# Window attention and four experts: values stored element-major, packed probabilities, and both norms applied on ScalarE

### What is the reference?

```python
# attention, on y = (x - mean) / sqrt(var + 1e-6), rolled by -3 in both image axes
q, k, v = split(y @ w_qkv.T)                       # each in windows of 49 tokens, 12 heads x 32
dots = q @ k.T * 32 ** -0.5 + pos_emb[rel] + mask  # 49 x 49 for each window and head
out  = softmax(dots) @ v
x = x + roll(out @ w_out.T + b_out, +3)
# experts, on t = (x - mean) / sqrt(var + 1e-5)
p = softmax(t @ gate_w + gate_b); keep the top 2 of 4; p /= sum(p) + 1e-9
h = gelu(t @ w1[e] + b1[e])                        # 96 -> 384
x = x + sum_e p[e] * (h @ w2[e] + b2[e])           # 384 -> 96
```

### What was edited?

- `v` is laid out `[2, D, PAIRS, HP]` per partition (odd/even head, element, pair, head pair) instead of `[PAIRS, 2, HP, 2*D]`; the columns of the values' weights are permuted on the host to match. ScalarE's copy writes runs of 6 elements. The zero halves are in `vd` alone now, so a values' transfer carries half the bytes, in one run of 3072 bytes for each partition. `vd` has 98 partitions in place of 128, and the 64 elements that one load takes from a partition lie 24 floats (96 bytes) apart.
- `kd` has the head outside the chunk, so that its writes are one run for each partition.
- `prob` is packed, 49 columns a head instead of 64; its transposes have 98 output partitions.
- Both norms are applied by ScalarE as `rs * x + shift`, with `shift = -mean * rs` from two more small GpSimd operations.
- Every engine's order, the ring, and the order of SyncE's transfers are new.

```diff
-RING = (("up8", 0), ("q0", 3), ("k1", 3), ("down1", 0), ("k2", 3), ("out", 1), ("up9", 0), ("down2", 0), ("q1", 3),
+RING = (("up7", 0), ("up8", 0), ("q0", 3), ("k2", 3), ("out", 1), ("v0", 3), ("q1", 3), ("q2", 3), ("up9", 0),
...
-        kd = sb("kd", [128, CHUNKS, HC, T])
-        v = sb("v", [128, PAIRS, 2, HP, 2 * D])
-        vd = sb("vd", [128, NW, HP, 2 * D])
-        prob = [sb(f"prob{n}", [128, HEADS, SLOT]) for n in range(PAIRS)]
-        probT = [sb(f"probT{n}", [128, HP, 2, N]) for n in range(2)]
+        kd = sb("kd", [128, HC, CHUNKS, T])
+        v = sb("v", [128, 2, D, PAIRS, HP])
+        vd = sb("vd", [2 * N, 2, 2, D, PAIRS, HP])
+        prob = [sb(f"prob{n}", [128, HEADS, N]) for n in range(PAIRS)]
+        probT = [sb(f"probT{n}", [2 * N, HP, 2, N]) for n in range(2)]
...
             def spread_values():
                 for odd in range(2):
                     for w2 in range(2):
-                        sp.dma_start(vd[SLOT * odd:SLOT * odd + N, w2:NW:2, :, :],
-                                     v[SLOT * w2:SLOT * w2 + N, :, odd, :, :]).then_inc(vd_done, 16)
+                        sp.dma_start(vd[N * odd:N * odd + N, w2, odd, :, :, :].rearrange("p d n h -> p (d n h)"),
+                                     v[SLOT * w2:SLOT * w2 + N, odd, :, :, :].rearrange(
+                                         "p d n h -> p (d n h)")).then_inc(vd_done, 16)
...
 # SyncE
             def turn(d):
-                if valid(d + 2):
-                    value_blocks(d + 2)
-                    load_residual(d + 2)
+                if valid(d + 3):
+                    key_blocks(d + 3)
+                    load_residual(d + 3)
                 if valid(d + 4):
                     load_x(d + 4)
-                if valid(d + 3):
-                    key_blocks(d + 3)
                 if valid(d):
                     store(d)
+                if valid(d + 3):
+                    value_blocks(d + 3)
...
-                        ins = nc.tensor.matmul(o[r, h // 2, w2, :, :], vd[:, 2 * p + w2, h, :],
+                        ins = nc.tensor.matmul(o[r, h // 2, w2, :, :], vd[:, w2, :, :, p, h].rearrange("p o d -> p (o d)"),
                                                probT[p % 2][:, h, w2, :], start=True, stop=True)
...
 # TensorE's turn, new order in full
+  ffn_up(d, 7..8); turn_probs(d+2, 0); scores(d+2, 3); queries(d+3, 0); keys(d+3, 2); out_project(d+1);
+  values(d+3, 0); queries(d+3, 1); turn_probs(d+2, 1); attend(d+2, 0); queries(d+3, 2); ffn_up(d, 9);
+  ffn_down(d, 1); ffn_up(d, 10); scores(d+3, 0); values(d+3, 1); ffn_up(d, 11); ffn_down(d, 2);
+  second_norm(d+1); ffn_down(d, 3); scores(d+3, 1); ffn_up(d+1, 0..2); turn_probs(d+2, 2); attend(d+2, 1);
+  values(d+3, 2); ffn_up(d+1, 3..4); scores(d+3, 2); ffn_up(d+1, 5); values(d+3, 3); first_norm(d+4);
+  turn_probs(d+2, 3); attend(d+2, 2); gate_scores(d+1); ffn_down(d+1, 0); keys(d+4, 0..1); attend(d+2, 3);
+  ffn_up(d+1, 6)
...
+            def normalise(dst, src, rs, shift, ready, done, s):
+                act.wait_ge(ready, s + 1)
+                for t in range(TILES):
+                    ins = nc.scalar.activation(dst[:, t, :], src[:, t, :], ACT.Identity, bias=shift[:, t:t + 1],
+                                               scale=rs[:, t:t + 1])
+                ins.then_inc(done, 1)
...
 # ScalarE's turn, new order in full
+  exponentials(d+2, 2); query_copy(d+3, 2); gelu(d, 9); down_copy(d, 1); gelu(d, 10); second_normalise(d+1);
+  values_copy(d+3, 1); gelu(d, 11); exponentials(d+2, 3); tT_copy(d+1); down_copy(d, 2); probT_copy(d+2, 1);
+  exponentials(d+3, 0); down_copy(d, 3); gelu(d+1, 0..2); first_normalise(d+4); values_copy(d+3, 2);
+  gelu(d+1, 3..4); probT_copy(d+2, 2); gelu(d+1, 5); values_copy(d+3, 3); xT_copy(d+4); exponentials(d+3, 1);
+  probT_copy(d+2, 3); gate_exponentials(d+1); down_copy(d+1, 0); key_copy(d+4, 0..1); gelu(d+1, 6..8);
+  query_copy(d+4, 0); probT_copy(d+3, 0); key_copy(d+4, 2); values_copy(d+4, 0); query_copy(d+4, 1)
...
-            def normalise(dst, src, mv, rs, rstd, done, s):
-                dve.wait_ge(rstd, s + 1)
-                for t in range(TILES):
-                    ins = nc.vector.tensor_scalar(dst[:, t, :], src[:, t, :], mv[:, t, 0:1], rs[:, t:t + 1],
-                                                  ALU.subtract, ALU.mult)
-                ins.then_inc(done, 1)
...
 # GpSimd, root()
+                pool.wait_ge(rstd, s + 1)
+                nc.gpsimd.tensor_tensor(shift[:, :], mv[:, :, 0], rs[:, :], ALU.mult).then_inc(scaled, 1)
+                pool.wait_ge(scaled, s + 1)
+                nc.gpsimd.tensor_tensor(shift[:, :], zero[:, :], shift[:, :], ALU.subtract).then_inc(ready, 1)
```

More of the change, by code:

```diff
@@ L62 @@
 CONSTS, WEIGHTS = 6 + 2 * WS, 9
-CLEARED_DVE, CLEARED_POOL = 11, 7
+CLEARED_DVE, CLEARED_POOL = 7, 6
 RING_BANKS = 3
-RING = (("up8", 0), ("q0", 3), ("k1", 3), ("down1", 0), ("k2", 3), ("out", 1), ("up9", 0), ("down2", 0), ("q1", 3),
-        ("q2", 3), ("v0", 3), ("up10", 0), ("up11", 0), ("v1", 3), ("v2", 3), ("T2", 1), ("v3", 3), ("down3", 0),
-        ("up0", 1), ("up1", 1), ("up2", 1), ("T1", 4), ("gate", 1), ("down0", 1), ("up3", 1), ("up4", 1), ("up5",
-        1), ("up6", 1), ("k0", 4), ("up7", 1))
+RING = (("up7", 0), ("up8", 0), ("q0", 3), ("k2", 3), ("out", 1), ("v0", 3), ("q1", 3), ("q2", 3), ("up9", 0),
[3 rows of a table added]
 DEPTH = 4
@@ L131, in metaformer_block @@
         bias = sb("bias", [128, 4, N])
+        zero = sb("zero", [LANES, TILES])
         minus_half = sb("minus_half", [LANES, TILES])
@@ L144, in metaformer_block @@
         rs1, rs2 = sb("rs1", [LANES, TILES]), sb("rs2", [LANES, TILES])
+        shift1, shift2 = sb("shift1", [LANES, TILES]), sb("shift2", [LANES, TILES])
         xhat = sb("xhat", [LANES, TILES, C])
@@ L192, in metaformer_block @@
         rstd1 = sem("rstd1")
+        scaled1 = sem("scaled1")
+        shifted1 = sem("shifted1")
         xhat_done = sem("xhat_done")
@@ L228, in metaformer_block @@
         rstd2 = sem("rstd2")
+        scaled2 = sem("scaled2")
+        shifted2 = sem("shifted2")
         that_done = sem("that_done")
@@ L281, in spread_keys @@
                     r = slice(h * D, h * D + D)
-                    sp.dma_start(kd[r, :, h, :], k[r, :, :]).then_inc(kd_done, 16)
+                    sp.dma_start(kd[r, h, :, :], k[r, :, :]).then_inc(kd_done, 16)
             def spread_values():
@@ L407, in values @@
                 pe.wait_ge(xT_done, s + 1)
-                wv = [w[:, 2 * HEADS * D:].rearrange("p (h o d) -> p o h d", o=2, d=D) for w in wqkv_hl]
+                wv = [w[:, 2 * HEADS * D:] for w in wqkv_hl]
                 for a, b in ((0, 0), (0, 1), (1, 0)):
@@ L426, in scores @@
                         o = ps_s[c // 2][SLOT * w2:SLOT * w2 + SLOT, (c % 2) * HC * N:(c % 2 + 1) * HC * N]
-                        ins = nc.tensor.matmul(o, q[:, c, w * N:w * N + SLOT], kd[:, c, :, w * N:w * N + N],
+                        ins = nc.tensor.matmul(o, q[:, c, w * N:w * N + SLOT], kd[:, :, c, w * N:w * N + N],
                                                start=True, stop=True)
@@ L435, in turn_probs @@
                 for h in range(HP):
-                    ins = nc.tensor.transpose(ps_pt[h // 4][:, (h % 4) * 128:(h % 4 + 1) * 128],
+                    ins = nc.tensor.transpose(ps_pt[h // 4][0:2 * N, (h % 4) * 128:(h % 4 + 1) * 128],
                                               prob[p][:, 2 * h:2 * h + 2, :], ident[:, :])
@@ L509, in turn @@
                 if valid(d):
+                    ffn_up(d, 7)
                     ffn_up(d, 8)
-                if valid(d + 1):
-                    attend(d + 1, 3)
                 if valid(d + 2):
                     turn_probs(d + 2, 0)
+                    scores(d + 2, 3)
                 if valid(d + 3):
                     queries(d + 3, 0)
[L517 to L520, removed]
                     keys(d + 3, 2)
@@ L523, in turn @@
                     out_project(d + 1)
+                if valid(d + 3):
+                    values(d + 3, 0)
+                    queries(d + 3, 1)
+                if valid(d + 2):
+                    turn_probs(d + 2, 1)
+                    attend(d + 2, 0)
+                if valid(d + 3):
+                    queries(d + 3, 2)
                 if valid(d):
                     ffn_up(d, 9)
-                    ffn_down(d, 2)
[L527 to L542, removed]
+                    ffn_down(d, 1)
+                    ffn_up(d, 10)
+                if valid(d + 3):
+                    scores(d + 3, 0)
+                    values(d + 3, 1)
+                if valid(d):
+                    ffn_up(d, 11)
+                    ffn_down(d, 2)
                 if valid(d + 1):
                     second_norm(d + 1)
-                if valid(d + 3):
-                    scores(d + 3, 0)
-                    values(d + 3, 3)
                 if valid(d):
                     ffn_down(d, 3)
-                if valid(d + 1):
```

(168 more changed lines are left out.)

### What did one profiled run look like?

The page is one execution under the profiler, slowest core; times in us unless marked ns, Lnnn a source line. Parts: engine busy times, 40 slices in busy tenths (PEclk is TensorE's granted clock), DMA queues, the critical chain, the costliest instruction groups (busy, mean ns, idle before and its releaser), DMA issues.

```text
span 4800.6 us, 177112 instructions
## 1 busy us (share of the span) xinstructions
PE 4543.9 (95%) x66308; PEld 3402.3 (71%) x66308; DVE 3695.0 (77%) x9894; ACT 3135.6 (65%) x5758; POOL 2065.9 (43%) x2190
## 2 busy tenths in 40 slices
PE   5999999999999999999999999999999999999998
PEld 3777777777777777777777777777777776777776
DVE  6778777777777787777778777777777777777775
ACT  3666666666666666666666666666666666666665
POOL 2444444444444444444444444444444444444444
PEclk9999999999999999999999999999999999999999
DMA  2222222222222222222222222222222222222221
GB/s 63 67 65 58 57 67 62 58 58 68 61 58 58 68 61 58 68 63 58 62 68 58 56 64 63 60 58 59 66 62 58 57 65 65 56 58 63 66 57 36
DMA packets 337775, 292.02 MB, mean 61 GB/s; under 512 B 187115, under 2 KB 337643, under 8 KB 337740
## 3 DMA queue, kind: packets, MB, share of 16 engines
q1 hardware_dynamic: 334840, 289.92, 22.3%
q10 hardware_dynamic: 2900, 1.61, 0.1%
HBM read 40.92 MB, written 19.27 MB: 13 GB/s over the span
## 4 chain that ended last, share of the span: by engine, by line
PE 43%; SPq 30%; DVE 14%; issue 6%; DMA 6%; DVEq 0%; ACT 0%; POOL 0%; POOLq 0%; ACTq 0%
SPq L292 16%; PE mm L371 14%; SPq L287 12%; PE ps_s L427 10%; PE mm L488 8%; PE ps_o L451 7%; DVE xhat L759 4%; DMA x_in<-in_x 3%; DMA kd<-k 2%; PE ps_pt L436 2%; DVE that L759 2%; DVE prob L777 2%; SPq L282 1%; PE mm L382 1%; DVE st L750 1%
## 5 line engine op out<-in xcount | busy, mean ns | idle before, releaser
L488 PE MATMUL mm<-w2s,hT 128*64 128x96 f32 x24576 | 1138.3, 250 | 1.5 <-ACT hT L672 1.4
L488 PEld LDWEIGHTS mm<-w2s,hT 128*64 128x64 f32 x24576 | 1069.2, 139 | 89.8 <-issue 82.1
L672 ACT ACTIVATE hT<-mm,drop 128x392 f32<-128x392 f32 x1536 | 849.8, 587 | 421.8 <-PE mm L371 408.5
L1013 POOL TENSOR_TENSOR yb<-yb,b2s 128x384 f32<-128x384 f32 x512 | 580.1, 1133 | 1108.9 <-ACT yb L605 1108.7
L427 PE MATMUL ps_s<-kd,q 128*64 128x196 f32 x6144 | 644.7, 345 | 136.5 <-DMA kd<-k 121.5
L1021 POOL TENSOR_TENSOR yb<-yb,gate 128x384 f32<-128x384 f32 x512 | 518.9, 1014 | 587.4 <-DVE gate L890 557.3
L427 PEld LDWEIGHTS ps_s<-kd,q 128*64 128x64 f32 x6144 | 425.7, 139 | 281.0 <-issue 183.5
L605 ACT ACTIVATE yb<-mm 128x384 f32<-128x384 f32 x512 | 251.0, 490 | 543.9 <-PE mm L488 543.9
L371 PE MATMUL mm<-tT_high,w_high 97*128 97x392 f16 x1536 | 515.0, 335 | 7.1 <-DVE tT_low L856 1.8
L777 DVE SCALAR_TENSOR_TENSOR prob<-ps_s,score_scale,bias 128x392 f32<-128x392 f32 (+1 forms) x1024 | 485.7, 516 | 35.0 <-PE ps_s L427 34.9
L371 PE MATMUL mm<-tT_low,w_high 97*128 97x392 f16 x1536 | 505.8, 329 | 0.0
(11 more groups left out here) (123 smaller groups left out, 8271.8 us busy)
## 6 DMA issues: line engine op xcount, KB each, us to landing
vd<-v SPq DMA_DIRECT2D x512, 294.0 KB
kd<-k SPq DMA_DIRECT2D x512, 147.0 KB, 2.9
x_in<-in_x SPq DMA_DIRECT2D x384, 42.0 KB
xr<-in_x SPq DMA_DIRECT2D x384, 42.0 KB
out<-acc SPq DMA_DIRECT2D x384, 42.0 KB
x_in<-in_x SPq DMA_DIRECT2D x128, 21.0 KB
xr<-in_x SPq DMA_DIRECT2D x128, 21.0 KB
out<-acc SPq DMA_DIRECT2D x128, 21.0 KB
```

The costliest lines, as they stand in the source:

```text
L488: ins = nc.tensor.matmul(ps[lanes, t * C:(t + 1) * C], hT[:, e * EC + j, tokens], w2s[:, e * EC + j, :], start=(j == 0), stop=(j == EC - 1))
L672: nc.scalar.activation(hT[:, n, 0:T], mm[bank(f"up{n}")][:, 0:T], ACT.Gelu, scale=drop[:, 1:2]).then_inc(gelu_done, 1)
L1013: nc.gpsimd.tensor_tensor(yb[e][:, :, :], yb[e][:, :, :], b2s[:, e:e + 1, :].broadcast_to([LANES, TILES, C]), ALU.add).then_inc(biased_don ...
```

### How long did it take before?

| | |
|---|---|
| median of three runs | 4766.46 us (4762.11 to 4794.74) |
| the profiled execution | 4802.37 us, span 4800.6 us |
| TensorE matmul busy | 4543.9 us (95%) |
| VectorE busy | 3695.0 us (77%) |
| ScalarE busy | 3135.6 us (65%) |
| GpSimd busy | 2065.9 us (43%) |
| granted TensorE clock | 0.986 of full |
| mean DMA rate | 61 GB/s, 292.02 MB |

### What happened to the run time?

The edit cost 4.0% of the run time.

The kernel after takes 4964.38 us (median of four, 4963.51 to 4964.9) against 4780.6 us before (median of four, 4762.11 to 4834.08): a ratio of 1.0402, 95% interval 1.0362 to 1.0442, so it is 4% slower. The ratios in this document leave out slow runs of the kernel before, here that of 4834.08, so they differ a little from the quotient of the medians. The forecast was 4860 us with a range of 4640 to 4940: the direction holds, the time lies outside the range.

A forecast was written before the change was run, and what follows sets the result against it. The prediction took TensorE to bound the kernel (4543.9 of 4800.6 us busy). It summed -150 - 20 + 30 + 250 = +110, less 15 for what the longer stream hides, to 4860 us, range 4640 to 4940.

The forecast's parts named there:

- what turns the sign: Attention times values: loads of values 96 bytes apart, taken to read at half pace, could make the change a loss; +250 us.
- The step that failed: Attention times values: 96 loads go from 3.12 to 6.24 us, the stream grows about 2 us a strip, 128 strips, 250 us.
- A further 15 us: TensorE: 15 us taken off the sum for what the longer stream of attention times values hides.
- 150 us from TensorE's waits: TensorE: most of the waits for the keys' transfer (121.5 us) and second norm (56.1) gone, about 150 us gained.
- The reason given first: SyncE's queue: the new order asks for the keys' transfer first in its turn; part of the 150 us, no size alone.
- Expected near 3750 us busy: ScalarE: from 3135.6 us, plus both norms at 250 to 300 and 256 more table loads at 328, about 3750.
- The 30 us for which it was to hold TensorE up: ScalarE: still under TensorE, but with fixed order and three banks it holds TensorE up now and then, 30 us.
- this relief: VectorE: freed of both normalisations (371.7 and 136.0 us), worth little by itself, as VectorE wasn't the limit.
- not 20: Probability transposes on TensorE: they load 98 instead of 128 columns; 20 us credited of their 436.5.
- The other side: Attention times values: strided loads keep their pace, time falls to about 4630 us; chance of faster by over 1% 0.28.

### Why the prediction missed its range

**The main cause of the slowdown, foreseen but undersized.** The forecast was 4860 us, within 4640 to 4940; 4964.4 was measured. The cause is that each loaded value of attention times values lies 96 bytes from the next: this took 418 us more of TensorE, which bounds the kernel. The forecast named these loads as what turns the sign, and took them to read at half pace. That is what happens: with the distance alone taken away the kernel takes 4547.0 us in place of 4964.4, a difference of 417 us, and the stream of a pair of windows (24 matmuls with their loads) goes from 1.73 to 0.91 us; with the distance alone put into the old kernel the stream goes from 0.91 to 1.73, and the time from 4800.9 to 5056.0 us. A load passed every 66.8 ns in place of 32.6. The Trainium skill (Advanced Engine Details and Errata, Memory Cachelines) says that at least two accesses to one 16-byte line are needed for full performance. The runs agree, with 33.4 ns a load at a distance of 8 bytes and 63.3 at 16.

**The step that failed is the size of that term.** The forecast read 3.12 us of loads a strip, doubled them to 6.24, and then let the stream grow by 2 us and 250 us in all. It gave no reason for 2 in place of 3.12, and its own figures rule it out: a stream of 3.63 + 2 = 5.63 us cannot hold 6.24 us of loads. Nothing hid: the stream of 3.63 us was already paced by its 3.12 us of loads, so it grew by the whole difference and a little more, 0.82 us for each of 512 pairs, 418 us. The doubling of 3.12 us taken in full, times 128, would have been 399 us. A further 15 us was to be hidden in TensorE's waits. In the new order there was next to nothing to hide in: TensorE was 99% busy, with or without the distance.

**The waits.** The forecast expected 150 us from TensorE's waits for the keys' transfer and for the second norm; these two fell from 121.5 to 4.6 and from 56.1 to nothing, 173 us, and all idle time by 191. The reason given first, the keys' place in SyncE's queue, is the right one for the keys: in the turn read, ready keys waited 7 us before their transfer was issued, now 0.1 us, while TensorE's new order leaves less time before the scores (8.2 us in place of 12.3). With the values' bytes doubled again the keys' waits stayed at 2.8 us. The halved bytes don't act there. They let the values land in the short slot that the new order leaves: with the old blocks of the values put back into the new kernel TensorE waited 442 us for them and the kernel took 5323 us. For the second norm, its later turn and its move to ScalarE were not tried apart.

**ScalarE.** Expected near 3750 us busy, measured 3822.5: both norms cost 392.5 us there and not 250 to 300, a figure that no row gave, and the 252 more table loads 323 us. The 30 us for which it was to hold TensorE up did not come; TensorE's waits for ScalarE are some 18 us, of which 10.1 is one wait near the start. VectorE is busy 350 us less (3695.0 to 3344.7), less than the 507.7 us that the two norms had taken there: its subtraction of the row maximum alone takes 50.5 us more (403.9 to 454.4). The forecast gave this relief little worth, and no run measured it alone.

**The transposes** of the probabilities fell by 10.7 us (436.5 to 425.8), not 20: they move 128 columns as before, and only the load got shorter (141 to 127 ns).

**The other side.** With loads at full pace the forecast said about 4630 us. The run that has them took 4547, so the rest of the change is worth about 5% (ratio 0.9462), more than credited. 190 us of idle time is in it, and 66 us less of TensorE's busy time, of which the transposes are 11. Most of the rest, a term that the forecast lacked, is the clock, 0.998 against 0.986: where the kernel before has its full clock its scores' matmuls take 334 ns, after it 335, and over the whole of the kernel before 345.

Put together, by TensorE: +418 for the strided loads, -66 for its other work, -191 idle, which is the span's +161 us. The forecast had +250, -20 and -135 (150 of waits gained, 30 lost to ScalarE, 15 hidden), +95 in all. So it was 168 us short on the stream, and 102 us of gains that it did not credit brought it nearer to the measured time; that part is luck.

### What carries over to other kernels?

Before a layout is chosen for its transfers, look at who reads it and how close that reader is to its limit: here 147 KB less for each transfer, for which TensorE waited 7.0 us in all in the old order, was paid with 0.82 us in every one of 512 matmul streams. When the loads of a stream take nearly all of its time (3.12 of 3.63 us), a factor on the loads goes into the kernel in full; don't credit overlap that the rows don't show. And an order that leaves one narrow slot for a single-buffered transfer makes the transfer's size a condition: undoing the values' layout without undoing the order cost more (5323 us) than the layout did (4964 us).

### What did the runs show of the hardware?

- A load of 64 float32 columns passed every 32.6 ns with elements 4 bytes apart, 33.4 at 8, 47.0 at 12, 63.3 at 16, 63.9 at 32 and 66.8 at 96: about 1 ns for each 16-byte piece touched, once that is over about 33 ns. So a distance of 8 bytes cost next to nothing.
- With the values' old blocks in the new kernel TensorE was busy for 0.36 of 3 us, and its granted clock was 0.50, the 1.2 GHz level, for the next 6 us. In that kernel 442 us of waiting came with 339 us of slower work, so a wait cost 1.8 times its length. In the kernel before, the waits for the keys were shorter, 0.97 us each, and the clock fell behind some of them only: it was 0.52 from 2703 to 2706 us, after 2 us in which TensorE was busy for 1.00 us, and 1.00 from 1525 to 2700 us, over which TensorE waited 31.5 us for keys.
- Four small normalising operations of 96 columns took 1.53 us on ScalarE (392.5 us for 256 groups of four), where the same two norms had cost VectorE 507.7 us in all.
